# Mixture of experts: token rows gathered by four indirect transfers from GpSimd in place of one plain load from SyncE

## The edit

The plain load of a tile's 448 rows, issued by SyncE, goes. GpSimd keeps two small integer tiles of row numbers, one for each of the two input buffers, filled once by iota and raised by 896 after each use. With them it issues four indirect transfers for each tile, each of which fetches 112 rows of 768 bytes into one of the four groups. The first two tiles are gathered at the head of GpSimd's program; every later one at the head of a step, before the low half of expert 0. The row numbers are raised behind the low half of expert 7, once the tile's four transfers have landed. VectorE waits for four transfers in place of one.

```diff
@@ mix_experts: tiles and semaphores
+    row_of = [sb(f"m_row_of{p}", [TP, T], mybir.dt.int32) for p in range(2)]
+    rows_ready = sem("m_rows_ready")
@@ SyncE
-            def load(tile):
-                n, k, p = tile
-                rows = src[bass.ds(n * N, N)].rearrange("(t p) e -> p t e", p=TP)
-                dma(h_in[p][:], rows, h_loaded[p])
-
-            load((0, 0, 0))
...
-            load((1, 0, 1))
...
             def step(st):
-                if st.next is not None and not st.first:
-                    n, k, p = st.next
-                    wait(sp, xn_ready, T * (n - 1))
-                    wait(sp, hb_ready, n - 1)
-                    load(st.next)
@@ GpSimd
+            def gather(tile):
+                n, k, p = tile
+                wait(pool, xn_ready, T * (n - 1))
+                wait(pool, hb_ready, n - 1)
+                pool.wait_ge(rows_ready, n + 1)
+                settled(pool, sb_const)
+                for t in range(T):
+                    nc.gpsimd.indirect_dma_start(
+                        out=h_in[p][:, t, :], out_offset=None, in_=src[:, :],
+                        in_offset=bass.IndirectOffsetOnAxis(ap=row_of[p][:, t:t + 1], axis=0)
+                    ).then_inc(h_loaded[p], 16)
+
+            def next_rows(tile):
+                n, k, p = tile
+                pool.wait_ge(h_loaded[p], 16 * T * (k + 1))
+                settled(pool, sb_const)
+                nc.gpsimd.tensor_scalar(row_of[p][:], row_of[p][:], float(2 * N), None, ALU.add).then_inc(rows_ready, 1)
...
             def step(st):
                 for e in range(NE):
+                    if e == 0 and st.next is not None and not st.first:
+                        gather(st.next)
                     if st.experts is not None:
                         low_z(e, st)
+                    if e == 7 and st.next is not None and not st.first:
+                        next_rows(st.next)
...
+            for p in range(2):
+                nc.gpsimd.iota(row_of[p][:], pattern=[[TP, T]], base=p * N, channel_multiplier=1).then_inc(rows_ready, 1)
+            for tile in ((0, 0, 0), (1, 0, 1)):
+                gather(tile)
+            for tile in ((0, 0, 0), (1, 0, 1)):
+                next_rows(tile)
             pool.wait_ge(weights_in, 16 * N_WEIGHTS)
             deviation((0, 0, 0))
             steps(pool, step)
@@ VectorE, statistics
-                dve.wait_ge(h_loaded[p], 16 * (k + 1))
+                dve.wait_ge(h_loaded[p], 16 * T * (k + 1))
```

## The program it belongs to

```python
def _L0_ffn_ref(x, w1, b1, w2, b2, down_w, down_b, up_w, gamma, beta):   # TOP_K = 2, E = 8 experts
    logits = _gelu(x @ w1 + b1) @ w2 + b2
    routing = jax.nn.softmax(logits, axis=-1)
    topv, topi = jax.lax.top_k(routing, TOP_K)
    sparse = jnp.sum(jax.nn.one_hot(topi, E, dtype=routing.dtype) * topv[..., None], axis=-2)
    sparse = sparse / (jnp.sum(sparse, axis=-1, keepdims=True) + EPS)
    z = _gelu(jnp.einsum('bsh,ehd->bsed', x, down_w) + down_b)
    expert_out = jnp.einsum('bsed,edh->bseh', z, up_w)
    moe_out = jnp.einsum('bseh,bse->bsh', expert_out, sparse)
    return _layer_norm(x + moe_out, gamma, beta)
...
h = _L0_tok_ref(x, L0_tok_weight, L0_tok_bias)
h = jnp.concatenate([h, txt], axis=1)
h = h + _L0_attn_ref(_layernorm(h, axis=-1), ...)
h = h + _L0_ffn_ref(_layernorm(h, axis=-1), ...)
```

## Baseline

| | |
|---|---|
| time, median of 3 | 4034.31 us (4026.32 to 4051.77) |
| time of the profiled execution | 4046.23 us |
| its span | 4044.5 us |
| mean granted TensorE clock, share of full | 0.949 |
| PE busy in the span | 3572.2 us, 88% |
| DVE busy | 2760.5 us, 68% |
| ACT busy | 1988.4 us, 49% |
| POOL busy | 1754.9 us, 43% |
| from 3000 to 3500 us: PE, DVE, ACT, POOL busy | 471.29, 433.98, 270.29, 271.78 us |
| the same stretch: granted clock, DMA share | 1.00, 0.06 |

### Profiler output for the unedited kernel

One profiled execution on the slowest core, in us unless ns is written; L12 is line 12 of the kernel. 1 busy time (PEld: TensorE's weight loads), 2 busy tenths in 40 slices (PEclk: granted clock), 3 DMA queues, 4 the chain that ended last, 5 costly groups with the idle time before them and its releaser, 6 DMA issues. The chain is left out here.

```text
span 4044.5 us, 93250 instructions
## 1 busy us (share of the span) xinstructions
PE 3572.2 (88%) x29731; PEld 2788.4 (69%) x29731; DVE 2760.5 (68%) x6558; ACT 1988.4 (49%) x3766; POOL 1754.9 (43%) x2133
## 2 busy tenths in 40 slices
PE   4995899898898988998988949999999999999998
PEld 4984555555555555555555529888888888888887
DVE  2554565566565666565565548888888888888886
ACT  4562444444444444444444445555555555555554
POOL 0002344444444444444444215555555555555554
PEclk9997898999999999999999869999999999999999
DMA  6653545455455455454454220000000000000000
GB/s 152 170 146 56 59 65 66 62 65 69 58 65 69 58 64 70 58 71 63 58 70 64 39 69 14 19 14 18 16 17 17 16 18 14 20 14 17 17 17 12
DMA packets 273472, 206.60 MB, mean 51 GB/s; under 512 B 25872, under 2 KB 269680, under 8 KB 269680
## 3 DMA queue, kind: packets, MB, share of 16 engines
q1 hardware_dynamic: 272144, 193.95, 31.3%
q10 hardware_dynamic: 1120, 9.63, 0.8%
HBM read 85.67 MB, written 36.47 MB: 30 GB/s over the span
## 5 line engine op out<-in xcount | busy, mean ns | idle before, releaser
L1024 DVE TENSOR_REDUCE a_mx<-a_sm 128x2 f32<-128x546 f32 x768 | 553.8, 721 | 392.2 <-PE a_sm L802 363.5
L1330 POOL TENSOR_TENSOR m_zl<-m_z,m_z_top 128x448 fp32r<-128x448 f32 x312 | 464.6, 1489 | 670.7 <-DVE m_z_top L40 670.7
L1383 PE MATMUL m_hid<-m_x_st,m_down_st 128*128 128x448 f32 x3120 | 697.5, 370 | 0.0
L872 ACT ACTIVATE a_p<-a_st 128x546 f32<-128x546 f32 x768 | 478.5, 623 | 275.7 <-PE a_st L799 252.3
L1383 PEld LDWEIGHTS m_hid<-m_x_st,m_down_st 128*128 128x128 f32 x3120 | 565.9, 189 | 40.5
L1463 ACT CAST m_zh<-m_z_top 128x896 fp32r<-128x896 f32 x312 | 294.6, 944 | 551.5 <-DVE m_z_top L40 551.5
L799 PE MATMUL a_sm<-a_kst,a_qst 96*128 96x273 bf16 x1536 | 376.7, 297 | 189.5 <-DVE a_mx L1024 186.8
L1225 PE MATMUL m_up_ps<-m_up_low,m_zh 128*112 128x192 f32 x2496 | 461.4, 266 | 78.0 <-POOL m_zl L1330 74.8
L1456 ACT ACTIVATE m_z<-m_hid,m_downb 128x448 f32<-128x448 f32 x624 | 383.6, 634 | 167.4 <-PE m_hid L1383 163.0
L1225 PE MATMUL m_up_ps<-m_up_high,m_zl 128*112 128x192 f32 x2496 | 449.6, 261 | 0.0
L1225 PE MATMUL m_up_ps<-m_up_high,m_zh 128*112 128x192 f32 x2496 | 449.3, 262 | 0.0
(11 more groups left out here) (170 smaller groups left out, 6640.7 us busy)
## 6 DMA issues: line engine op xcount, KB each, us to landing
a_qst<-a_parts SPq DMA_DIRECT2D x384, 102.4 KB, 4.6
a_kst<-a_parts SPq DMA_DIRECT2D x384, 102.4 KB, 5.4
t_pix<-x SPq DMA_DIRECT2D x42, 896.0 KB, 18.9
m_h<-mixed_scratch SPq DMA_DIRECT2D x39, 336.0 KB, 3.2
out<-m_y SPq DMA_DIRECT2D x39, 336.0 KB, 2.8
mixed_scratch<-a_ho SPq DMA_DIRECT2D x64, 192.0 KB
tokens_scratch<-t_tok ACTq DMA_DIRECT2D x14, 672.0 KB, 12.4
a_hf<-tokens_scratch SPq DMA_DIRECT2D x64, 96.0 KB
```

The lines of the kernel that those rows point to most:

```text
L872: nc.scalar.activation(prob[h // HG][:, h % HG], st[:, :, 0:NT], ACT.Exp).then_inc(exp_done, 1)
L1024: nc.vector.tensor_reduce(mx[:, :, h], sm[:, :, 0:NT], AX.X, ALU.max).then_inc(max_done, 1)
L1330: nc.gpsimd.tensor_tensor(z_low[e % 2][:, 1, :], z[e % 2][:, 1, :], z_top[e % 2][:, 1, :], ALU.subtract).then_inc(z_low_rest, 1)
L1383: last = pe.matmul(o, left[:, i, :], right[:, j, :], start=(i == 0), stop=(i == NL - 1))
```

## On the chip

Slower: a run takes 0.75% more time than it did.

| | before | after |
|---|---|---|
| time, median | 4035.35 us (6 runs, 4026.32 to 4051.77) | 4066.72 us (6 runs, 4063.07 to 4074.4) |
| ratio, 95% interval | | 1.0075, 1.0055 to 1.0095 |
| span of the profiled execution | 4044.5 us | 4072.6 us |
| POOL busy | 1754.9 us | 1910.4 us |
| PE busy | 3572.2 us | 3571.9 us |

The account below looks back on a forecast made before the run. TensorE sets the expert stage's pace, with GpSimd's urgent low half of expert 0 delayed: 6.4 us of work, 2.0 over the gap, less 0.4 backlog, is 1.6 us in 37 steps, 59 us; 4034 + 59 is 4093, given as 4090, range 4030 to 4190.

Parts of the forecast that it names:

- nothing that TensorE waits for is removed: Expert stage: the change takes away nothing TensorE waits for, so a gain is hardly possible; faster by over 1% 0.03.
- the latency of the transfers: Token row loads: rows are needed only half a step later, so latency of the new transfers is harmless.
- the sum: GpSimd ahead of expert 0: 6.4 us of work, 2.0 over the gap, less 0.4 backlog; 1.6 us in 37 steps, 59 us.
- a case to which the prediction gave 0.35: Whole kernel: time stays within 1% of the time before, chance 0.35.
- the longer gap of 4.42 us: GpSimd between low halves of expert 7 and expert 0: its longest gap, free for only 4.42 us.
- a step for 41.4 us: Expert stage: the steady step is 41.4 us, with TensorE setting the pace.
- A gather was priced too high: GpSimd, each gather: building 112 row descriptors estimated at 1.4 us, 0.9 to 2 possible.
- 0.8 us for the row numbers: GpSimd, each step: 0.8 us for the row numbers, part of 6.4 us with four gathers.
- the subtraction to stay 1.58 us long: GpSimd, low half of expert 0: runs from 3210.58 to 3212.16 in the kernel before; no shortening was foreseen.
- What VectorE's backlog swallows: VectorE's mask of expert 2: its backlog swallows some 0.4 us of a late TensorE.
- TensorE has no slack: Up matmuls of expert 0: start at 3212.41 behind GpSimd's low half, then TensorE runs without gaps into the next expert.
- The start was given nothing: Start of the stage: eight gathers in sequence, but GpSimd idled 13.73 us there for the last weights; nothing added.

## Afterwards

### Why the prediction was nearly right, and where its terms were off

**The main cause.** GpSimd works its program in order, and the four gathers and the row numbers keep it for 5.3 us in one step and 5.5 us in the next in front of a subtraction (the low half of expert 0) that TensorE is waiting for, in a gap that was 4.42 us long in the one and 3.97 us in the other. With the old plain loads kept and GpSimd merely kept busy there for 5.2 to 5.4 us by idle powers, each of the 37 steps became 0.39 us longer; with the fourth gather moved behind that subtraction, the cost of a step fell from 0.58 to 0.19 us. In all the steps cost 21.6 us and the start of the stage 6.0 us, of 28.1 us between the two profiled spans; the medians differ by 31 us (4035.35 to 4066.72, ratio 1.0075, 95% interval 1.0055 to 1.0095).

**What was right.** The prediction had the direction and the place: slower, since nothing that TensorE waits for is removed, and through GpSimd's time ahead of expert 0, not through the latency of the transfers. The measured time lies in the range of 4030 to 4190 us. But the sum came to 59 us where 31 were measured, and 4066.72 us lies just within 1% of the time before, a case to which the prediction gave 0.35 against 0.62 for a slowdown of more than 1%. The sum was as near as it was partly by luck: its 59 us stood for the steps alone, which cost 21.6 us, and 6 us of the start, which it had left out, made up for a part of that. Five terms account for this. Besides, it took the longer gap of 4.42 us for every step, where every second one has 3.97 us, and a step for 41.4 us, where a pass of two takes 83.2 us (41.6 us each); the first made it 0.22 us too low per step, the second entered no sum.

**A gather was priced too high: 1.4 us, measured 1.25 us.** No row of the kernel before had one, and the estimate came from a small instruction of GpSimd. A gather of 112 rows shows 0.94 us of work and 0.30 us before it; the first of the four takes 1.20 us, and in every second step the fourth takes 1.14 us. The Trainium skill, page "DMA: Bandwidth & Descriptors", section "SWDGE vs HWDGE vs iDMA", says that software on GpSimd computes the descriptors of a transfer issued there; the trace agrees in that GpSimd is busy for 0.94 us each, whereas SyncE's plain load took 0.32 us.

**The row numbers and the subtraction were overpriced.** The sum had 0.8 us for the row numbers; they take 0.22 us and 0.17 us of issue. And it took the subtraction to stay 1.58 us long. In the kernel before it starts beside VectorE's own subtraction on the same tiles (3210.58 and 3210.54 us); in the kernel after that one is over when it starts (3229.29 and 3229.34 us), and it takes 1.15 us, so 0.43 us of the delay comes back. That running alone is what makes it shorter is read from these rows and was not tried by itself. So the subtraction ended 0.44 us late in one step and 1.10 us late in the next (7.52 to 7.96 us and 7.08 to 8.18 us from the start of the one ahead of it), not 2.0 us.

**What VectorE's backlog swallows was somewhat less than the 0.4 us foreseen.** The mean of 0.77 us of lateness cost 0.58 us per step, so 0.2 us were swallowed; with powers in the gathers' place 0.65 us of lateness cost 0.39 us. Beyond that the assumption holds that TensorE has no slack: with two more gathers, 2.5 us, its idle time grew by 2.4 us per step, and its lower clock made 4.57 us per step of it.

**VectorE held beside the gathers was missing from the sum.** An addition over 4 numbers per partition takes 0.32 us beside a gather and 0.17 us without one, and the mask behind it takes 0.71 us in place of 0.63 us in every second step. Where the fourth gather is moved and GpSimd is in time, this is on the path and makes the 0.19 us per step, 7 us in all, that moving it did not remove. With all four gathers in one place the subtraction on GpSimd ends last, so the hold is partly hidden behind it: four gathers cost 0.19 us per step more than the powers, of which 0.12 us are a later subtraction and only the rest can come from VectorE having less room to swallow it. How the two parts split there was not tried by a run of its own. It is absent where GpSimd does powers in place of the gathers (0.17 us), so the gathers cause the hold and not GpSimd's being busy. The Trainium skill, page "SBUF — State Buffer", section "Who interferes with whom", states that a VectorE tensor_scalar may enter a mode that needs the pair of ports it shares with GpSimd, and that the later of the two then waits. The trace agrees that such an instruction is held, here by 0.15 us: the addition that begins 0.60 us into a gather ends with it, within 0.02 us. But the hold does not last for the whole of every gather: a mask over 896 numbers per partition that began 0.20 us into a gather took its usual 0.63 us and ended 0.12 us ahead of it. That the ports are the mechanism is argued from the page and not isolated by a run.

**The start was given nothing and cost 6.0 us.** The argument was that GpSimd idled 13.73 us there for the last weights. But eight gathers one after the other are issued only by 2374.1 us and land beside the weights' own transfers, and the program raises the row numbers, which waits for the second tile's landing at 2382.4 us, ahead of the first tile's deviation. That deviation now runs 20.2 us behind the stage's first instruction, where the weights had allowed it after 14.3 us. Without the extra wait it could have run after 16.1 us, when VectorE had the first tile's statistics, so some 2 us come from the first tile's late rows and some 4 us from the wait; no run took the wait away alone. With plain loads for the first two tiles the start took 61.2 us again, not 67.0. The idle time was there; late rows and an extra wait placed inside it ran past its end.

### What to carry to other kernels

Price work that is put on an in-order engine by the gap in front of its next urgent instruction, in every step of the loop's pass and not in one, and not by the engine's share of busy time: GpSimd was 43% busy, and 0.9 us too much in one place in one step, 1.6 us in the next, cost time in every step. Spread issues of transfers over several gaps: three gathers ahead of the urgent instruction and one behind it cut the cost of a step from 0.58 to 0.19 us. At a stage's start look for new waits on a landing that stand ahead of unrelated work in the same program.

### What the runs showed of the hardware that was not expected

- A TensorE wait that repeats in each step can have a second price. With two gathers more, six in all, TensorE waited 2.54 us in one step, then ran at a granted clock of 0.57 for 4 us, matmul pairs at 0.57 us in place of 0.36 us; in seven steps in a row the clock fell in this way. The two gathers, 2.5 us, cost 4.57 us per step, of which some 1.9 us were longer matmuls. With four gathers the waits for GpSimd's subtractions were 1.3 us at most from 3000 to 3500 us, and the clock from 3000 to 3500 us stayed at 1.00. The Trainium skill, page "TensorE: Matmul & The Clock Gate", section "HAM oscillation — how this bites in real kernels", describes a kernel that waits for a transfer in every tile of its loop and starts each tile at the lower clock; here the wait was for GpSimd, and the granted clocks agree.
- What GpSimd does decides how much VectorE is held. Beside selections over 1060 numbers per partition three tensor_tensor instructions of VectorE took 1.11 to 1.17 us each in place of 0.42 us, and that kernel lost 4.25 us per step although GpSimd was done in time and still idled 1.79 us for VectorE; beside gathers they kept their 0.41 to 0.43 us and only the small addition and, in every second step, the mask were held; beside powers over 5 numbers per partition neither was (0.17 and 0.63 us).
- VectorE can hold a gather too. One that began 0.29 us behind the start of VectorE's own subtraction took 1.14 us; one that began 0.26 us ahead of it took 0.93 us.
